# Ordering edge tiles by node in 16 bits, with the signs on ScalarE, four and five batches behind the index copies

**Trace summary.** How to read it: one execution, slowest core, us unless ns; L and a number is a source line. 1 busy time by engine, 2 the same in 40 slices (tenths; PEclk the granted TensorE clock), 3 DMA queues, 4 the chain that set the end, 5 groups by cost and what they waited for, 6 DMA issues and landing times. The chain is left out here.

```text
span 9630.7 us, 116377 instructions
## 1 busy us (share of the span) xinstructions
PE 5618.2 (58%) x23243; PEld 4037.5 (42%) x23244; DVE 5051.2 (52%) x13202; ACT 1713.1 (18%) x5158; POOL 4336.0 (45%) x4372
## 2 busy tenths in 40 slices
PE   2735776366777665886663346583545555455644
PEld 1114224364555433775563345472333333333343
DVE  8944665426665325776426653424545545455442
ACT  1012553230001212443220000030000000000121
POOL 4647662135552343661434310044757747577013
PEclk6968898686777757997876655596767777677777
DMA  0011331222221121221000000023333423333012
GB/s 11 4 37 25 91 89 34 67 74 85 66 66 31 50 70 59 84 85 27 11 18 5 4 2 0 0 77 97 105 96 105 103 75 105 96 105 103 21 47 89
DMA packets 318762, 557.66 MB, mean 58 GB/s; under 512 B 111730, under 2 KB 206452, under 8 KB 318196
## 3 DMA queue, kind: packets, MB, share of 16 engines
q0 software_dynamic: 190848, 444.00, 17.7%
q1 hardware_dynamic: 127732, 111.69, 3.6%
HBM read 483.88 MB, written 69.69 MB: 57 GB/s over the span
## 5 line engine op out<-in xcount | busy, mean ns | idle before, releaser
L495 PE MATMUL l_edges_psum<-l_edges_rows,l_edges_pick 128*125 128x256 f32 (+1 forms) x4160 | 1527.1, 531 | 1107.4 <-issue 682.3
L495 PEld LDWEIGHTS l_edges_psum<-l_edges_rows,l_edges_pick 128*125 128x125 f32 x4160 | 1039.1, 262 | 1544.8 <-issue 1128.2
L521 DVE TENSOR_TENSOR l_conv_sums<-l_conv_sums,l_edges_psum 125x257 f32 (+1 forms) x1664 | 702.1, 422 | 917.6 <-issue 508.6
L459 POOL DMA_INDIRECT l_edges_rows<-l_rows,l_edges_index x832 | 815.1, 980 | 664.5 <-ACT l_edges_index L471 224.4
L459 POOL DMA_INDIRECT l_edges_rows<-l_table_edges,l_edges_index x832 | 789.2, 949 | 354.6 <-issue 244.9
L521 DVE TENSOR_TENSOR l_sums<-l_sums,l_edges_psum 125x512 f32 (+1 forms) x832 | 460.0, 553 | 395.0 <-issue 281.4
L198 POOL DMA_INDIRECT src_groups_record_slots<-src_groups_rec_s,src_groups_slot_s x400 | 518.8, 1297 | 231.6 <-issue 116.6
L1752 POOL DMA_INDIRECT l_edges_rows<-l_messages,l_edges_index x416 | 415.1, 998 | 333.9 <-ACT l_edges_index L1764 215.8
L495 PE MATMUL l_edges_psum<-l_edges_scaled,l_edges_pick 128*125 128x512 f32 x832 | 435.3, 679 | 192.6 <-DVE l_edges_pick L511 171.7
L1976 PE MATMUL l2f_edges_turned_p<-ident,l2f_edges_score 128*125 128x128 f32 x1120 | 239.7, 404 | 457.1 <-DVEq L2007 425.9
L459 POOL DMA_INDIRECT l_edges_rows<-l_table_nodes,l_edges_index x416 | 394.7, 949 | 244.5 <-issue 123.3
(11 more groups left out here) (892 smaller groups left out, 11592.8 us busy)
## 6 DMA issues: line engine op xcount, KB each, us to landing
l_edges_rows<-l_rows,l_edges_index POOLq DMA_INDIRECT x832, 2.7
l_edges_rows<-l_table_edges,l_edges_index POOLq DMA_INDIRECT x832, 2.8
l0f_e_w<-in_L_ffn_W SPq DMA_DIRECT2D x16, 512.0 KB, 9.9
l_edges_rows<-l_messages,l_edges_index POOLq DMA_INDIRECT x416, 2.8
l_edges_rows<-l_table_nodes,l_edges_index POOLq DMA_INDIRECT x416
l_edges_rows<-l_table_mid,l_edges_index POOLq DMA_INDIRECT x416, 2.8
src_groups_record_slots<-src_groups_rec_s,src_groups_slot_s POOLq DMA_INDIRECT x400, 2.6
l_rows<-l_norm_out_s SPq DMA_DIRECT2D x50, 125.0 KB
```

Of the source, the lines that this page charges most:

```text
L459: nc.gpsimd.indirect_dma_start(out=rows[:, j, k, 0:D], out_offset=None, in_=table, in_offset=bass.IndirectOffsetOnAxis(ap=index[:, j, k:k ...
L495: ins = nc.tensor.matmul(psum[0:TP, j % NP, k, 0:W], pick[:, j % 4, k, :], source, start=True, stop=True)
L521: v.tensor_tensor(total, total, psum[0:TP, j % NP, k, 0:W].unsqueeze(1), ALU.add)
```

**Starting point.**

| | us |
|---|---|
| median of 3 runs (9632.0 to 9635.46) | 9634.39 |
| profiled execution, its own time | 9632.58 |
| its span, first to last instruction | 9630.7 |
| PE busy in the span | 5618.2 |
| VectorE (DVE) busy | 5051.2 |
| GpSimd (POOL) busy | 4336.0 |
| ScalarE (ACT) busy | 1713.1 |

**Computes.**

```python
msg = x @ M
agg = jax.ops.segment_sum(msg[edge_src], edge_dst, num_segments=x.shape[0])
return jax.nn.relu(self_term + agg)
```

**Patch.**

`NodeOrder` works in 16-bit tiles and hands two steps to ScalarE. The diagonal is made by ScalarE, four activations of 128x128 per batch, and holds only 128 times the place; a second small product adds the partition. ScalarE takes the sign of the difference of keys instead of VectorE's comparison, four more activations. TensorE adds the signs up (`rank`), four products with one column. VectorE makes the permutation from twice the column number and the rank that it reads from PSUM, and `keep` adds back a shift that the 16-bit records carry. ScalarE's phases stand behind its index copy in each slot, with lags of four and five batches. Ten operations of VectorE prepare the tiles ahead of the loop.

```diff
--- before.py
+++ after.py
@@ -479,7 +479,8 @@
                                                    scale=records[:, bass.ds(q * K + k, 1), word])
                 ins.then_inc(rows_scaled, 1)
 
-            run_slots(act, Q, NB, [(0, number)] + ([(2, scale)] if weighted else []))
+            run_slots(act, Q, NB, [(0, number)] + ([(2, scale)] if weighted else [])
+                      + ([] if beside is None else beside.scalar_phases(act)))
 
         @block.tensor
         def _(pe):
@@ -1628,72 +1629,104 @@
 
 
 
-    def __init__(self, core, name, records, ordered_records, K, unroll):
+    def __init__(self, core, name, records, ordered_records, room, K, unroll):
         self.core, self.name, self.records, self.ordered_records = core, name, records, ordered_records
-        self.K, self.unroll = K, unroll
+        self.room, self.K, self.unroll = room, K, unroll
 
     def allocate(self, c):
         nc, name, K = self.core.nc, self.name, self.K
 
-        def sb(n, shape):
-            return c.enter_context(nc.sbuf_tensor(f"{name}_{n}", shape, F32))
-
-        self.own, self.diag = sb("own", [128, ET_MAIN]), sb("diag", [128, 2, K, 128])
-        self.rank, self.perm = sb("rank", [128, K]), sb("perm", [128, 2, K, 128])
+        def sb(n, shape, dt=F32):
+            return c.enter_context(nc.sbuf_tensor(f"{name}_{n}", shape, dt))
+
+        self.high, self.less_own = (self.room[:, i * ET_MAIN:(i + 1) * ET_MAIN] for i in range(2))
+        self.pair = self.room[:, 2 * ET_MAIN:3 * ET_MAIN].bitcast(F16).rearrange("p (t w) -> p t w", w=2)
+        self.ident_b, self.ones_b, self.own_row = sb("ident_b", [128, 128], BF16), sb("ones_b", [128, 128], BF16), sb("own_row", [1, K * 128], BF16)
+        self.twice_col = sb("twice_col", [128, 128])
+        self.shift = sb("shift", [128, K, 2])
+        self.diag, self.sign = sb("diag", [128, 2, K, 128], BF16), sb("sign", [128, 2, K, 128], BF16)
+        self.perm = sb("perm", [128, 2, K, 128], F16)
         self.own_p = c.enter_context(nc.psum_tensor(f"{name}_own_p", [128, 2, 512], F32))
         self.moved_p = c.enter_context(nc.psum_tensor(f"{name}_moved_p", [128, 2, 512], F32))
-        self.diag_made, self.own_made, self.ordered, self.moved = (
-            c.enter_context(nc.semaphore(f"{name}_{n}")) for n in ("diag_made", "own_made", "ordered", "moved"))
+        self.ready, self.diag_made, self.own_made, self.signs_made, self.ranks_made, self.ordered, self.moved, self.kept = (
+            c.enter_context(nc.semaphore(f"{name}_{n}"))
+            for n in ("ready", "diag_made", "own_made", "signs_made", "ranks_made", "ordered", "moved", "kept"))
+
+    def scalar_phases(self, act):
+        nc, K = self.core.nc, self.K
+
+        def make_diag(q, j):
+            if isinstance(q, int) and q == 0:
+                act.wait_ge(self.ready, 1)
+            reuse(act, self.own_made, q, j, 2, self.unroll)
+            for k in range(K):
+                ins = nc.scalar.activation(self.diag[:, j % 2, k, :], self.ident_b[:], ACT.Copy, scale=self.high[:, bass.ds(q * K + k, 1)])
+            ins.then_inc(self.diag_made, 1)
+
+        def compare(q, j):
+            act.wait_ge(self.own_made, q + 1)
+            reuse(act, self.ranks_made, q, j, 2, self.unroll)
+            for k in range(K):
+                ins = nc.scalar.activation(self.sign[:, j % 2, k, :], self.own_p[:, j % 2, k * 128:(k + 1) * 128], ACT.Sign,
+                                           bias=self.less_own[:, bass.ds(q * K + k, 1)])
+            ins.then_inc(self.signs_made, 1)
+
+        return [(4, make_diag), (5, compare)]
 
     def tensor_phases(self, pe):
         nc, K = self.core.nc, self.K
 
         def spread_own(q, j):
             pe.wait_ge(self.diag_made, q + 1)
-            reuse(pe, self.ordered, q, j, 2, self.unroll)
-            nc.tensor.matmul(self.own_p[:, j % 2, :], self.core.ones[:], self.diag[:, j % 2, :, :].rearrange("p k e -> p (k e)"),
-                             start=True, stop=True).then_inc(self.own_made, 1)
+            reuse(pe, self.signs_made, q, j, 2, self.unroll)
+            nc.tensor.matmul(self.own_p[:, j % 2, :], self.ones_b[:], self.diag[:, j % 2, :, :].rearrange("p k e -> p (k e)"),
+                             start=True, stop=False)
+            nc.tensor.matmul(self.own_p[:, j % 2, :], self.ones_b[0:1, :], self.own_row[:], start=False, stop=True).then_inc(self.own_made, 1)
+
+        def rank(q, j):
+            pe.wait_ge(self.signs_made, q + 1)
+            reuse(pe, self.kept, q, j, 2, self.unroll)
+            for k in range(K):
+                ins = nc.tensor.matmul(self.moved_p[:, j % 2, 256 + k:257 + k], self.sign[:, j % 2, k, :], self.ones_b[:, 0:1], start=True, stop=True)
+            ins.then_inc(self.ranks_made, 1)
 
         def move(q, j):
             pe.wait_ge(self.ordered, q + 1)
             for k in range(K):
                 ins = nc.tensor.matmul(self.moved_p[:, j % 2, 2 * k:2 * k + 2], self.perm[:, j % 2, k, :],
-                                       self.records[:, bass.ds(q * K + k, 1), :], start=True, stop=True)
+                                       self.pair[:, bass.ds(q * K + k, 1), :], start=True, stop=True)
             ins.then_inc(self.moved, 1)
 
-        return [(0, spread_own), (2, move)]
+        return [(1, spread_own), (2, rank), (3, move)]
 
     def vector_phases(self, dve):
 
         nc, K = self.core.nc, self.K
         v, wide_k = nc.vector, [128, K, 128]
-        v.tensor_scalar(self.own[:], self.records[:, 0:ET_MAIN, 1], 128.0, self.core.row[:, 0:1], ALU.mult, ALU.add)
-        dve.drain()
-
-        def make_diag(q, j):
-            reuse(dve, self.own_made, q, j, 2, self.unroll)
-            v.tensor_tensor(self.diag[:, j % 2, :, :], self.core.ident[:].unsqueeze(1).broadcast_to(wide_k),
-                            self.own[:, bass.ds(q * K, K)].unsqueeze(2).broadcast_to(wide_k), ALU.mult).then_inc(self.diag_made, 1)
+        v.tensor_scalar(self.high, self.records[:, 0:ET_MAIN, 1], 128.0, None, ALU.mult)
+        v.tensor_scalar(self.less_own, self.records[:, 0:ET_MAIN, 1], -128.0, self.core.row[:, 0:1], ALU.mult, ALU.subtract)
+        v.tensor_scalar(self.pair[:, :, 0], self.records[:, 0:ET_MAIN, 0], -HALF_N, None, ALU.add)
+        v.tensor_copy(self.pair[:, :, 1], self.records[:, 0:ET_MAIN, 1])
+        v.tensor_copy(self.ident_b[:], self.core.ident[:])
+        v.memset(self.ones_b[:], 1.0)
+        v.tensor_copy(self.own_row[:].rearrange("p (k e) -> p k e", k=K), self.core.col[0:1, :].unsqueeze(1).broadcast_to([1, K, 128]))
+        v.tensor_scalar(self.twice_col[:], self.core.col[:], 2.0, -127.0, ALU.mult, ALU.add)
+        v.memset(self.shift[:, :, 0], HALF_N)
+        v.memset(self.shift[:, :, 1], 0.0)
+        dve.drain().then_inc(self.ready, 1)
 
         def order(q, j):
-            dve.wait_ge(self.own_made, q + 1)
-            lower = self.diag[:, j % 2, :, :]
-            v.tensor_tensor(lower, self.own_p[:, j % 2, :].rearrange("p (k e) -> p k e", k=K),
-                            self.own[:, bass.ds(q * K, K)].unsqueeze(2).broadcast_to(wide_k), ALU.is_lt)
-            dve.drain()
-            v.tensor_reduce(self.rank[:], lower, AX_X, ALU.add)
-            dve.drain()
+            dve.wait_ge(self.ranks_made, q + 1)
             reuse(dve, self.moved, q, j, 2, self.unroll)
-            v.tensor_tensor(self.perm[:, j % 2, :, :], self.core.col[:].unsqueeze(1).broadcast_to(wide_k),
-                            self.rank[:].unsqueeze(2).broadcast_to(wide_k), ALU.is_equal)
-            dve.drain().then_inc(self.ordered, 1)
+            v.tensor_tensor(self.perm[:, j % 2, :, :], self.twice_col[:].unsqueeze(1).broadcast_to(wide_k),
+                            self.moved_p[:, j % 2, 256:256 + K].unsqueeze(2).broadcast_to(wide_k), ALU.is_equal).then_inc(self.ordered, 1)
 
         def keep(q, j):
             dve.wait_ge(self.moved, q + 1)
-            v.tensor_copy(self.ordered_records[:, bass.ds(q * K, K), :],
-                          self.moved_p[:, j % 2, 0:2 * K].rearrange("p (k w) -> p k w", w=2))
-
-        return [(0, make_diag), (3, keep), (1, order)]
+            v.tensor_tensor(self.ordered_records[:, bass.ds(q * K, K), :],
+                            self.moved_p[:, j % 2, 0:2 * K].rearrange("p (k w) -> p k w", w=2), self.shift[:], ALU.add).then_inc(self.kept, 1)
+
+        return [(4, keep), (3, order)]
 
 
 def max_edges(core, name, table, records, edge_group, best):
@@ -2564,7 +2597,7 @@
         sums, sums_t = sb("sums", [TP, NT, D]), sb("sums_t", [128, KC, N])
         own, other = sb("own", [128, KC, D]), sb("other", [128, KC, D])
         ordered = spare[:, 0:2 * ET_MAIN].rearrange("p (t w) -> p t w", w=2)
-        sum_edges(core, "l1_edges", table, *by_dst, sums, beside=NodeOrder(core, "order_dst", by_dst[0], ordered, 4, 8))
+        sum_edges(core, "l1_edges", table, *by_dst, sums, beside=NodeOrder(core, "order_dst", by_dst[0], ordered, spare[:, 2 * ET_MAIN:5 * ET_MAIN], 4, 8))
```

**Forecast.** VectorE was taken to set the changed stage's pace, before and after. From 9634 us, 221 for three operations came off and 5 for preparation and a longer chain were added: 9418 us, range 9380 to 9455.

**Outcome.** The kernel now needs 2.7% less time.

The kernel took 9366.84 us (median of 4 runs, 9364.83 to 9375.25) against 9633.97 us before (9632.0 to 9635.46): a ratio of 0.9725, 95% interval 0.9708 to 0.9741, 267 us less. That is faster than the whole forecast range of 9380 to 9455 us.

The account below looks back on a forecast made before the run.

Parts of the forecast that it names:

- what stays on VectorE: Changed stage: the permutation, the copy back, the choosing, the additions and the register loads stay on VectorE.
- the three operations: Changed stage: diagonal 71.3 us, comparison 70.8, sum of ranks 71.3, plus 7.7 idle, leave VectorE, 221 us in all.
- the forecast's busy and idle time of VectorE: Stage before: 554 us busy, with 194 us idle before the additions, add up to 748 us of VectorE's path.
- The 5 us that the forecast added: Ahead of the stage's loop and at its end: preparation and a longer chain add some 5 us, an estimate.
- VectorE still sets the pace: Changed stage: VectorE takes about 5.7 us a batch, so GpSimd's 5.0 us isn't quite reached.
- VectorE's idle time is its own: Before VectorE's additions: the 194 us idle are mostly its own loads and steps, though the profile blames TensorE for half.
- TensorE and ScalarE have room: Changed stage: ScalarE's activations take 3.1 us a batch; TensorE's 16-bit ordering products take less than 272 us beside 313.6 of sums.
- The case for a slower kernel: Index copies wait behind signs: gathers, sums, signs loop over five batches; at 40 us, 9650 us; chance of slower 0.02.

**Why the prediction was wrong in size.**

The main cause of the gain is that VectorE, which works through the stage's 104 batches one after the other and sets the pace there, got a shorter path: 10.27 us for two batches instead of 15.62. The stage fell from 821 to 549 us and the kernel by 267 us; the 5 us between them lie behind the stage and weren't traced. Two things shortened the path. A drain (an instruction by which the program has VectorE finish what stands in front of it) that VectorE no longer makes after each permutation accounts for 56.6 us: with the drain alone put back the changed kernel took 9423.42 us. The other 210.6 us came with three wide operations that VectorE no longer does (the diagonal, the comparison, the sum of ranks); the rest of the change, 16-bit tiles, gave nothing alone (9630.47 us against 9633.75).

- **The step that failed: what stays on VectorE.** The forecast took off the three operations and said that the permutation and the choosing stay as they are. It overlooked that the diff replaces the drain behind the permutation, which raised a semaphore, with a semaphore raised by the permutation itself. That term, put at nothing, measured 56.6 us, 0.54 us a batch. With it the forecast of 9418 us would have been 9361 us. The rows before had a sign of it: the forecast's busy and idle time of VectorE added up to 748 us of an 821 us stage, and among the 73 us left over were 31.3 us of idle time before the choosing, which is the operation right behind the drain.
- **A smaller miss: the three operations were put at 221 us and were worth 210.6.** Their rows before add 213 us of busy time and 7.7 of idle time. But they overlapped their neighbours: with the drain put back VectorE's busy time in the stage was 354 us against 554 before, 200 less. The 21.4 us of idle time before the diagonal, which the forecast left out without a reason, weren't gained, and that was luck: they now stand before the copy back of the records (20.3 us). The 5 us that the forecast added for preparation and a longer chain at the end happen to cancel half of this miss, so the kernel with the drain put back came within 6 us of the 9418.
- **What the drain costs.** The drain isn't in the listing of groups. It shows as idle time of the instructions behind it: 31.3 us before the choosing, which became 0.2 us, and 194 us before the additions, which became 180. The choosing moved from 0.28 us behind the permutation to 0.09 us ahead of its recorded end. The reading is that VectorE's queue prepared nothing past the drain; the timeline fits it, and the run with the drain put back shows the price, not the inner working. Taken out of the kernel before instead, the drain gave back only 19 us (9615.07 us), as that loop then lost time at every turn (last section). The Trainium skill, page "VectorE: DVE Perf Modes", section "The DRAIN you can't avoid", reports that in a chain of copies a semaphore after each cost nothing extra, and that an operation that nothing holds back starts before the pipeline of the one in front has emptied. The 0.09 us agree with the second; the first was not measured apart here, as the kernels with and without the drain raise one semaphore per permutation alike.
- **VectorE still sets the pace: right, at 5.1 us a batch and not 5.7.** The kernel with three gathers per batch instead of four took 9367.48 us, so the gathers at 5.0 us a batch are not the limit, if only by a hair.
- **VectorE's idle time is its own: right.** The forecast took the idle time before the additions for register loads, though the profile put half of it down to TensorE. With 16-bit tiles alone TensorE was busy for 475 instead of 585 us in the stage, and the kernel took 9630.47 us, no change. With ScalarE's half of the change alone the additions' idle time was 179.2 us, of which the profile put 3.8 down to TensorE. That register loads fill it is read from the code; no run took them out.
- **TensorE and ScalarE have room: right, but not because of 16 bits.** ScalarE's activations took 412 and 368 ns against the 392 ns assumed. With ScalarE's half of the change alone, everything in 32 bits, the kernel took 9370.57 us, the same as with the whole change. The forecast had TensorE's room hang on shorter products; in that run TensorE was busy for 505 of the stage's 554 us, at a granted clock of 0.92, and had room in 32 bits.
- **The case for a slower kernel was a real mechanism.** The forecast named a loop of gathers, sums and signs, since the index copies stand behind the signs in ScalarE's queue. With no lag and a lag of one instead of four and five, these steps ran one after the other, 13.54 us a batch, and the kernel took 10235.32 us in the one run taken. So the lags of four and five batches keep that loop off.

**What to carry to other kernels.**

Read a diff for waits and drains as well as for operations: on an engine that sets the pace, a drain is in no list of groups, but it shows as "issue" time before the instructions behind it, and here that was worth a quarter of what three wide operations were. Add up the busy and idle time of the engine that sets the pace until it fills the stage; here the part that was left over held the missed term. When work moves to an engine that also feeds a queue of transfers, let the moved work lag several batches behind the feeding, so that the transfers never wait for a result of their own last batch; here that decided 870 us, by one run. A narrower type needn't pay on an engine that isn't waited for: 16 bits on TensorE were worth nothing that could be measured, with or without the rest of the change.

**What the runs showed of the hardware that I had not expected.**

TensorE's durations before a change aren't its demand after it. The same 32-bit key products took 899 ns each at a mean granted clock of 0.72, in the kernel before, and 646 ns at 0.92, with ScalarE's half of the change alone, in a stage that kept TensorE busy for 505 of 554 us. With 16-bit tiles alone it was busy for 475 of 821 us at 0.61, and the products that sum the messages, which that edit leaves as they are, took 607 ns, against 543 in the kernel before and 427 at 0.92. These means lie between the two levels of the clock, 1.2 and 2.4 GHz: over these three stages, the busier TensorE was, the more of the faster level it had. The runs show the two side by side; what the clock follows was not tested by itself.

One loop brought in instructions again at every turn. With only the drain taken out of the kernel before, VectorE stood still for 2.4 to 2.75 us at each turn of its loop, where 0.70 us was usual, and the instruction queue moved 47 packets in 600 us instead of 4; of an expected 52 us only 19 were left. The Trainium skill, page "Runtime: NRT & Kernel Launch", section "Instruction fetch mechanics", says that a taken branch to a target outside the pages at hand forces a fetch before execution goes on. The packets and the waits, one turn apart, agree with that; why it struck this loop and not the almost equal one before isn't shown.
